# A two-layer decoder on one core: a split output product, staggered groups around three normalisations, ternary rounding between carry steps

**Trace summary.** How to read it: one execution, slowest core, us unless ns; L and a number is a source line. 1 busy time by engine, 2 the same in 40 slices (tenths; PEclk the granted TensorE clock), 3 DMA queues, 4 the chain that set the end, 5 groups by cost and what they waited for, 6 DMA issues and landing times. The chain is left out here.

```text
span 1001.7 us, 13198 instructions
## 1 busy us (share of the span) xinstructions
PE 854.8 (85%) x5450; PEld 547.5 (55%) x5453; DVE 509.1 (51%) x1043; ACT 372.5 (37%) x599; POOL 167.1 (17%) x111
## 2 busy tenths in 40 slices
PE   5999396899999889999879999747999999951836
PEld 3444146666666564448735777644476666640325
DVE  7033939467787221211524011724167877568675
ACT  2436522156556431110033111103336565632553
POOL 4910005100000000000130121897100000000000
PEclk9999699589999999999979999986969999995877
DMA  9000440200000020000130000000000000000002
GB/s 313 1 0 1 167 167 1 63 1 1 3 2 2 1 84 1 0 1 0 46 103 0 1 1 1 1 0 6 10 1 2 1 2 2 1 1 1 1 1 84
DMA packets 15885, 26.94 MB, mean 27 GB/s; under 512 B 1104, under 2 KB 11984, under 8 KB 15056
## 3 DMA queue, kind: packets, MB, share of 16 engines
q1 hardware_dynamic: 15312, 25.94, 7.4%
q0 software_dynamic: 512, 0.13, 0.1%
HBM read 23.88 MB, written 2.10 MB: 26 GB/s over the span
## 5 line engine op out<-in xcount | busy, mean ns | idle before, releaser
L708 DVE TENSOR_REDUCE arena<-ps 128x2 f32<-128x512 f32 x256 | 165.3, 687 | 103.8 <-PE ps L1201 103.5
L502 ACT ACTIVATE xn<-ps 128x512 f32<-128x512 f32 x256 | 139.4, 595 | 137.9 <-PE ps L1206 137.7
L1201 PE MATMUL ps<-arena 32*128 32x256 f32 x896 | 155.0, 439 | 5.3 <-DVE arena L708 2.2
L1131 PE MATMUL ps<-arena,wA 128*128 128x512 f32 x320 | 140.1, 600 | 16.7 <-DVE arena L685 16.7
L1206 PE MATMUL ps<-arena 32*128 32x256 f32 x896 | 141.2, 413 | 0.0
L1131 PEld LDWEIGHTS ps<-arena,wA 128*128 128x128 f32 x320 | 61.8, 194 | 93.9 <-issue 76.3
L1206 PEld LDWEIGHTS ps<-arena 32*128 32x128 f32 x896 | 93.0, 191 | 34.5 <-ACT xn L502 23.6
L1201 PEld LDWEIGHTS ps<-arena 32*128 32x128 f32 x896 | 104.8, 203 | 12.6 <-DVE arena L708 6.4
L372 POOL TENSOR_SCALAR rstd<-mv 128x4 f32<-128x4 f32 x24 | 6.3, 264 | 517.4 <-DVE mv L620 517.3
L1273 PE MATMUL ps<-arena,wB 128*128 128x512 f32 x192 | 82.6, 592 | 0.0
L1217 PE MATMUL ps<-xn,arena 128*32 128x256 f32 x1024 | 69.4, 389 | 0.0
(11 more groups left out here) (217 smaller groups left out, 1218.1 us busy)
## 6 DMA issues: line engine op xcount, KB each, us to landing
arena<-in_ctx_k SPq DMA_DIRECT2D x2, 2048.0 KB, 7.6
arena<-in_ctx_v SPq DMA_DIRECT2D x2, 2048.0 KB, 12.6
wA<-in_w_rglru SPq DMA_DIRECT2D x1, 2304.0 KB, 12.7
x<-in_x SPq DMA_DIRECT2D x4, 512.0 KB, 5.5
arena<-in_ctx_T SPq DMA_DIRECT2D x1, 2048.0 KB, 7.4
xn<-in_w SPq DMA_DIRECT2D x2, 1024.0 KB, 6.1
out_x<-x SPq DMA_DIRECT2D x4, 512.0 KB, 3.5
wB<-in_w_gate_up SPq DMA_DIRECT2D x1, 1536.0 KB, 11.9
```

The source lines that it names most:

```text
L502: nc.scalar.activation(probs[:, u % 2, :, h % 4, :], ps[:, bank, :].rearrange("p (k q) -> p k q", k=2), ACT.Exp, scale=DH ** -0.5 if n els ...
L708: nc.vector.tensor_reduce(A["m"][:, h // 8, :, h // 4 % 2, HP * (h % 4) + R_MAX], ps[:, bank, :].rearrange("p (q k) -> p q k", q=2), AX.X, ...
L1131: last = nc.tensor.matmul(ps[:, 2 * g + m, :], wt[:, k, m * P:(m + 1) * P], st[:, k, tok(g)], start=(i == 0), stop=(i == total - 1))
L1201: last = nc.tensor.matmul(ps[:, bank, qt * S:(qt + 1) * S], q[:, qt * P:(qt + 1) * P], k, start=True, stop=True)
```

**Old kernel.**

| what | value |
|---|---|
| time, median of 3 (lowest to highest) | 1004.19 us (1002.08 to 1004.26) |
| the profiled execution's own time, its span | 1003.46 us, 1001.7 us |
| busy: PE, DVE, ACT, POOL | 854.8, 509.1, 372.5, 167.1 us |
| granted clock of PE, mean | 0.917 |
| 129 to 150 us (both-direction output product): PE busy | 21.00 us |
| 150 to 190 us (second normalisation): PE busy, clock | 28.34 us, 0.83 |
| 455 to 510 us (down product, fourth normalisation): PE busy, clock | 46.18 us, 0.92 |
| 640 to 660 us (end of the states, product with Cm): PE busy, POOL busy | 16.17 us, 19.84 us |
| 660 to 690 us (fifth normalisation): PE busy, POOL busy, clock | 10.14 us, 23.49 us, 0.64 |
| 720 to 885 us (second attention): PE busy, clock | 160.99 us, 0.94 |

**Task.**

```python
x = x + L0_attn(ln(x))    # two gated linear recurrences, one forward, one backward in time
x = x + L0_xattn(ln(x))   # 16 heads of 16, keys and values are the context itself
x = x + L0_ffn(ln(x))     # silu(x @ Wg) * (x @ Wu) @ Wd, width 768
x = x + L1_attn(ln(x))    # u = gelu(x @ W_u + b_u) * sigmoid(x @ W_g + b_g); state space below
x = x + L1_xattn(ln(x))   # q, k, v projected, masked softmax over the context
x = x + L1_ffn(ln(x))     # int8 activations, ternary weights
# L0_attn
x = gelu((h_fwd @ Wo_fwd + bo_fwd + h_bwd @ Wo_bwd + bo_bwd) / 2 + identity) @ ld_W + ld_b + identity
# L1_attn, one step in time
s = s @ A.T + u_t @ Bm.T
y = s @ Cm.T + D
# the ternary weights of L1_ffn
gamma = mean(abs(w)) + EPS
wq = clip(round(w / gamma), -1, 1) * gamma
```

**Patch.**

- The output product of the two recurrences is issued in two passes, forward for four groups, then backward for four groups into the same sums.
- The bias rows of three blocks are added by GpSimd later, tile by tile, once the following stage has begun (`late_bias_row`).
- Down product, transposes and first gate product of the state space block are interleaved by group (`LN3_ORDER`); transposes and query product of the second attention likewise (`Q1_ORDER`).
- An attention's first scores wait for three groups of queries, not four.
- The values are no longer multiplied by the mask; the column of ones carries it instead.
- The rounding of the ternary weights moves from GpSimd to VectorE, a sixth of it behind every second of the carry steps.
- The last position of every four states is copied from the carries; two of the eight closing products and sums fall away.
- GpSimd issues the mask rows' DMAs ahead of `norm_scale(4)` and the clearing of the maxima.

```diff
+Q_PER_GROUP = (2, HG)
+Q1_ORDER = (("T", 0), ("T", 1), ("Q", 0), ("T", 2), ("Q", 1), ("T", 3), ("Q", 2), ("Q", 3))
+LN3_ORDER = (("N", 0), ("N", 1), ("T", 0), ("N", 2), ("T", 1), ("U", 0), ("N", 3), ("T", 2), ("U", 1), ("U", 2), ("T", 3), ("U", 3))
...
+            def late_bias_row(n, r, begun, every):
+                pool.wait_ge(ln_done, (n + 1) * NG)
+                for g in range(NG):
+                    pool.wait_ge(begun, every * (g + 1))
+                    for t in range(TG * g, TG * (g + 1)):
+                        last = nc.gpsimd.tensor_tensor(x[:, t, :], x[:, t, :], rows[:, r, :], ALU.add)
+                    last.then_inc(prebias, 1)
...
-            bias_row(1, R_WOUT, 8)
+            late_bias_row(1, R_WOUT, att[0]["P2_done"], 8)
             norm_scale(2)
             norm_scale(3)
-            bias_row(3, R_D, 12)
+            late_bias_row(3, R_D, wu_done, 1)
...
-            for g in range(NG):
...
-                nc.gpsimd.tensor_tensor(v, v, keep[:, tl].unsqueeze(2).broadcast_to([P, TG, H * HP]), ALU.mult).then_inc(v1_masked, 1)
-
-            for n, (wf, wb) in enumerate(((w1f, w1b), (w2f, w2b))):
...
-            pool.wait_ge(y_mm, NG)
-            pool.wait_ge(wtern_step, 6)
-            norm_scale(4)
-            nc.gpsimd.memset(slots(5)[:, 0:1024], 0.0).then_inc(m_zero, 1)
             pool.wait_ge(k1_done, HG * NG)
...
-            bias_row(4, R_PROJ, 16)
+            norm_scale(4)
+            pool.wait_ge(fin_mm, 6)
+            nc.gpsimd.memset(slots(5)[:, 0:1024], 0.0).then_inc(m_zero, 1)
+            late_bias_row(4, R_PROJ, att[1]["P2_done"], 8)
             norm_scale(5)
...
+            def ternary(step):
+                n, at = step // 3, step % 3
+                wf, wb = ((w1f, w1b), (w2f, w2b))[n]
+                if at == 0:
+                    dve.wait_ge(gamma_step, 2 * n + 2)
+                    nc.vector.tensor_scalar(wf, wf, qs[:, 12 + 3 * n:13 + 3 * n], -1.0, ALU.mult, ALU.max).then_inc(wtern_step, 1)
...
                         nc.vector.tensor_tensor(e, e, ps[:, bank, 0:KD * NB].rearrange("p (m b) -> p m b", m=KD), ALU.add).then_inc(mid_done, 1)
+                        if a % 2 == 0 and a // 2 - UP // 2 - 1 < 6:
+                            ternary(a // 2 - UP // 2 - 1)
...
-            for i in range(4):
+            s_end = sT.rearrange("p k (x j i) -> p k x j i", j=4, i=4)[:, :, :, :, 3]
+            for k in range(KD):
+                nc.vector.tensor_copy(s_end[:, k, :, 0:3], carry_j[:, k, :, 1:4])
+                last = nc.vector.tensor_copy(s_end[:, k, :, 3].rearrange("p (b n) -> p b n", b=NB), ends[:, k, :, 1:NBLK + 1])
+            last.then_inc(st_done, 1)
+            for i in range(3):
...
-            for g in range(NG):
-                pe.wait_ge(h_done, NG + g + 1)
-                features(g, None, None, wo_mm, [(wA[:, 3], U[0]), (wA[:, 7], U[1])])
+            for d in range(2):
+                for g in range(NG):
+                    if d == 0:
+                        pe.wait_ge(gate_done, 3 * NG + g + 1)
+                    pe.wait_ge(h_done, d * NG + g + 1)
+                    for m in range(KD):
+                        for k in range(KD):
+                            last = nc.tensor.matmul(ps[:, 2 * g + m, :], wA[:, 4 * d + 3, k, m * P:(m + 1) * P], U[d][:, k, tok(g)],
+                                                    start=(d == 0 and k == 0), stop=(d == 1 and k == KD - 1))
+                    if d == 1:
+                        last.then_inc(wo_mm, 1)
...
+            for kind, g in LN3_ORDER:
+                if kind == "N":
+                    pe.wait_ge(h_mul, 5 * NG + g + 1)
+                    tokens(g, w_dn, hT, 6, dn_mm)
+                elif kind == "T":
+                    pe.wait_ge(resid[2], g + 1)
+                    pe.wait_ge(ln_done, 3 * NG + g + 1)
+                    transposes(3, g)
+                else:
+                    pe.wait_ge(xnT_done, NG + g + 1)
+                    features(g, wA[:, 0], xn3T, wu_mm)
...
-            for i in range(4):
+            for i in range(3):
...
             for g in range(NG):
-                pe.wait_ge(st_done, 7 if g < 2 else 8)
+                pe.wait_ge(st_done, 6 if g < 2 else 7)
                 tokens(g, wA[:, 4], sT, KD, y_mm)
+            for kind, g in Q1_ORDER:
+                if kind == "T":
+                    pe.wait_ge(resid[3], g + 1)
+                    pe.wait_ge(ln_done, 4 * NG + g + 1)
+                    transposes(4, g)
+                    continue
+                pe.wait_ge(xnT_done, 2 * NG + max(g + 1, 2))
                 for c in range(HG):
-                    padded(g, c, qk_w[:, :, 0], xn4T, HG * (g % 2) + c, q1_mm)
+                    if 0 < g < NG - 1:
+                        pe.wait_ge(q_done[1], HG * (g - 1) + c + 1)
+                    padded(g, c, qk_w[:, :, 0], xn4T, HG * (g == NG - 1) + c, q1_mm)
```

More of the change, by code:

```diff
@@ L298, in decoder @@
             sem(n) for n in ("ends_zero", "loc_mm", "loc_done", "mid_mm", "mid_done", "carry_set", "fin_mm", "d_done", "st_done", "y_mm"))
-        k1_mm, v1_mm, v1_done, v1_masked, q1_mm = (
-            sem(n) for n in ("k1_mm", "v1_mm", "v1_done", "v1_masked", "q1_mm"))
+        k1_mm, v1_mm, v1_done, q1_mm = (
+            sem(n) for n in ("k1_mm", "v1_mm", "v1_done", "q1_mm"))
         h5_done, wsum_part, wsum_mm, gamma_step, wtern_step, f1_mm, f1_gelu, f2_mm, out_stored = (
@@ L374, in norm_scale, with bias_row @@
                     nc.gpsimd.tensor_tensor(rstd[:, tl], rstd[:, tl], mhalf[:, :], ALU.pow).then_inc(ln_rstd, 1)
-            def bias_row(n, r, count, also_norm=False):
+            def bias_row(n, r, count):
                 for g in range(NG):
@@ L380, in bias_row @@
                     row = rows[:, r, :].unsqueeze(1).broadcast_to([P, TG, D])
[L381 to L384, removed]
+                    nc.gpsimd.tensor_tensor(x[:, tl, :], x[:, tl, :], xn[:, tl, :], ALU.add).then_inc(prebias, 1)
+                    count += 1
+                    pool.wait_ge(prebias, count)
                     nc.gpsimd.tensor_tensor(x[:, tl, :], x[:, tl, :], row, ALU.add).then_inc(prebias, 1)
                     count += 1
+            def late_bias_row(n, r, begun, every):
[5 more added lines that the diff above has]
+                    last.then_inc(prebias, 1)
             norm_scale(0)
             pool.wait_ge(consts_loaded, 32)
-            bias_row(0, R_LD, 0, also_norm=True)
+            bias_row(0, R_LD, 0)
             nc.gpsimd.tensor_scalar(keep[:, :], mask_pt8[:, :], -1.0, 1.0, ALU.mult, ALU.add).then_inc(v_pads, 1)
@@ L403, in _ @@
             nc.gpsimd.memset(slots(6)[:, 0:1024], 0.0).then_inc(m_zero, 1)
-            bias_row(1, R_WOUT, 8)
+            late_bias_row(1, R_WOUT, att[0]["P2_done"], 8)
             norm_scale(2)
             norm_scale(3)
-            bias_row(3, R_D, 12)
+            late_bias_row(3, R_D, wu_done, 1)
             pool.wait_ge(loc_mm, 8)
             nc.gpsimd.memset(ends[:, :, :, 0:1], 0.0).then_inc(ends_zero, 1)
-            nc.gpsimd.memset(ATT[1]["v"][:, :, :, DH:DH + 1], 1.0).then_inc(v_pads, 1)
+            nc.gpsimd.tensor_copy(ATT[1]["v"][:, :, :, DH], keep[:, :].unsqueeze(2).broadcast_to([P, NT, H])).then_inc(v_pads, 1)
             nc.gpsimd.memset(ATT[1]["v"][:, :, :, DH + 1:HP], 0.0).then_inc(v_pads, 1)
-            for g in range(NG):
-                tl = slice(TG * g, TG * (g + 1))
-                pool.wait_ge(v1_done, 2 * (g + 1))
-                v = ATT[1]["v"][:, tl, :, :].rearrange("p t h e -> p t (h e)")
-                nc.gpsimd.tensor_tensor(v, v, keep[:, tl].unsqueeze(2).broadcast_to([P, TG, H * HP]), ALU.mult).then_inc(v1_masked, 1)
-            for n, (wf, wb) in enumerate(((w1f, w1b), (w2f, w2b))):
[L420 to L425, removed]
-            pool.wait_ge(y_mm, NG)
-            pool.wait_ge(wtern_step, 6)
-            norm_scale(4)
-            nc.gpsimd.memset(slots(5)[:, 0:1024], 0.0).then_inc(m_zero, 1)
             pool.wait_ge(k1_done, HG * NG)
@@ L526, in _ @@
                     nc.scalar.activation(silu_g[:, g, :], ps[:, 2 * g, :], ACT.Silu).then_inc(silu_done, 1)
-            for g in range(NG):
[L528 to L531, removed]
+            for kind, g in LN3_ORDER:
+                if kind == "T":
+                    transposed(3, xn3T, xnT_done, g)
+                elif kind == "U":
+                    act.wait_ge(wu_mm, g + 1)
+                    evac(gelu_u, g, ACT.Gelu, cols[:, C_BU:C_BU + 2], sem_done=wu_done)
             for g in range(NG):
@@ L550, in _ @@
                     if i:
-                        act.wait_ge(st_done, n - 1)
+                        act.wait_ge(st_done, n)
                     nc.scalar.activation(dP[:, :, 256 * h:256 * (h + 1)], ps[:, n, :].rearrange("p (m c) -> p m c", m=KD), ACT.Copy).then_inc(d_done, 1)
-            for g in range(NG):
-                transposed(4, xn4T, xnT_done, g)
-            for g in range(NG):
+            for kind, g in Q1_ORDER:
```

(49 more changed lines are left out.)

**Outcome.** Change in run time: -5.2%.

The changed kernel takes 950.33 us (median of 4 runs, 949.17 to 955.1) against 1003.33 us before (median of 4, 1002.08 to 1004.26). The ratio is 0.948, with a 95% interval of 0.945 to 0.951: 53.0 us, about 5%, faster. The profiled execution is the slowest of the four, 955.1 us with a span (first to last instruction) of 953.3 us, so the two traces show 48.4 of the 53.0 us.

A forecast was written before the change was run, and what follows sets the result against it. TensorE, busy for 85% of the span, was taken as the bound, with most idle time saved reaching the end. Terms: 14.5 + 9.5 - 8 + 8 + 22 - 1 = 45 us, so 959 us, 8 times in 10 between 949 and 969.

The forecast's parts named there:

- Output product: Output product of the recurrences: forward half fits into TensorE's 16.73 us wait for backward scans; next product starts 14.5 us earlier.
- Second normalisation: Second normalisation: without bias rows beside the 8.06 us scaling, and first scores not awaiting the last queries, 9.5 us gained.
- Fourth normalisation: Fourth normalisation: group 0's scaling stands behind group 1's sum, so TensorE waits before transposes of three groups; 8 us lost.
- the forecast's 13 us less the 9 us of before: Fourth normalisation: TensorE stands about 13 us before transposes of groups 0, 1, 2, where it idled about 9 us.
- Closing products: States to queries: two of eight closing products go, GpSimd stops holding VectorE up; product with Cm starts 8 us earlier.
- Product with Cm to the second attention: Fifth normalisation: 14.91 us wait for GpSimd's power goes, staggered queries hide most of 12.5 us of transposes; 22 us gained.
- Rounding between carry steps: Carry steps: the rounding on VectorE should fit between them; 1 us of loss allowed.
- The way to a slower kernel: Fourth normalisation: standing keeps TensorE at half clock through 48 us of down and gate products, doubling them: 1007 us; slower 0.02.

**Why the time fell by 53 us, where 45 were forecast.**

**The cause.** TensorE was the busy engine, and the change took 39.6 us of its idle time and 8.8 us of its busy time away, net of a part that added idle time. The largest single cause was the order of GpSimd's program: the rounding of the ternary weights had its inputs at 566 us, but stood behind a masking of values that came only at 630 us, and GpSimd's part of the fifth normalisation, the variance to the power -1/2, stood behind the rounding. TensorE waited 14.9 us there. With only these two loops of the kernel before exchanged, it took 985.1 us in place of 1002.7: 17.6 us, a third of the whole. Two more causes are each shown by a run: the output product split by direction, alone, 12.6 us (990.1 us); bias rows that no longer run beside the scaling of the second normalisation, 7.8 us in their stretch (put back alone, 961.3 in place of 950.3 us). The interleaving of down product, transposes and first gate product around the fourth normalisation works against these: with it undone alone, the kernel took 938.6 us.

**Output product: forecast 14.5 us, measured 13.6 in its stretch and, with the split alone, 13.5 by the spans.** The step was that the forward half fits into the 16.7 us of waiting for the backward scans. It holds; the forward half took 13.90 us and left 3.0 us of waiting. The backward half took 15.7 us, not 13.9, as its groups follow scans that come every 3.6 us (2.44 us each, behind a VectorE product of 1.20 us).

**Second normalisation: forecast 9.5 us, measured 10.0.** The step was that the scaling, 8.06 us beside GpSimd's bias rows, goes back to little, and that the scores start before the last queries. It holds: 1.98 us, and with the bias row put back 8.06 us again, which is 7.8 us of the stretch. The rest is a wait of 2.12 us for ScalarE ahead of the first scores, which is gone after the change, and stays gone with the bias row put back. The Trainium skill, SBUF — State Buffer, section Who interferes with whom, says that GpSimd and a VectorE instruction in a two-port mode exclude each other for a whole instruction, and counts `tensor_scalar`, the operation of this scaling, among those that can enter such a mode. The trace agrees: the scaling of four tiles stretched by 6.1 us while three adds of GpSimd took 7.1. The same section of the Trainium skill says that a VectorE instruction with one SBUF input outside those modes is not held up; the trace of before agrees, as a sum with a PSUM operand took 1.22 us beside the rounding and 1.22 us without it.

**Fourth normalisation: forecast 8 us lost, measured 10.4.** The step was that the scaling of a group stands behind the sum of the next one, so that TensorE waits 4.4 us before the transposes of each of three groups. It waited 4.53 us three times. The term that was too small is the waiting: the forecast's 13 us less the 9 us of before leave 4 us, and 4 more for the half clock. Of the 10.4 us measured, 6.2 are idle time (15.0 against 8.8 us: the three waits, and one of 1.40 us for a copy ahead of the last gate products that the forecast left out) and 4.3 are work that took longer (TensorE busy for 79.1 against 74.8 us). The transposes behind a wait ran at a granted clock of 0.50, 8 of them in 1.94 us in place of 1.04. The fuller comparison is with all four groups of each kind issued together and the bias rows still late: 77.2 against 94.0 us, so the order cost 16.8 us. The forecast put nothing down for the late bias rows here, which gave 6.4 us (83.6 to 77.2): it took this normalisation's scaling as one of 1.35 us without them, but the last of the four had taken 7.45 us beside them, and takes 1.38 us without. So the net loss came near the forecast in part by luck: a larger cost stands against a gain that the forecast left out.

**Closing products: forecast 8 us, measured 8.0.** Two of eight products fall away, 3.2 us (13.9 to 10.7, the rounding already off); the rest, 18.7 to 13.9 with the two loops of GpSimd exchanged, is put to VectorE's sums, for which TensorE had waited and which no longer run beside the rounding: six with both inputs in SBUF took 14.5 us beside it, and 1.09 us each while GpSimd stood idle.

**Product with Cm to the second attention: forecast 22 us, measured 23.1.** The step was that the 14.9 us of waiting go and that interleaving hides most of 12.5 us of transposes. The first holds. The second was mis-assigned: the interleaving by itself gave 4.1 us (with transposes and query products issued kind by kind again, 51.6 in place of 47.5 us). Of the rest, 12.2 came with the rounding moved ahead, and 6.9 stayed with the order undone. These are put, by argument, mostly to GpSimd's powers in this normalisation: the first now starts 6.9 us behind the start of the product with Cm, where with the loops exchanged it started 14.1 us behind it. Up to 0.9 us may be the earlier start of the scores. That the 22 us came out near is luck as far as its second part goes.

**Rounding between carry steps: forecast 1 us lost, measured none.** Each pass took VectorE about 1.25 us; the carry steps stayed at 92.3 us. That VectorE does it is not what helped: with the rounding put back on GpSimd, without the masking in front, the kernel took 953.5 us, within the spread of the changed one, and the stretches were the same to 0.1 us.

**The terms together.** Those measured in the traces come to 44.4 us (13.6 + 10.0 - 10.4 + 0.1 + 8.0 + 23.1), against a forecast sum of 45; the single terms were off by up to 2.4 us either way, so part of that nearness is chance. What the forecast left out are the stretches that the change hardly touches: both attentions and the last block came out 5.2 us shorter in this trace, at a higher granted clock, and the gate products ahead of the output product ended 1.2 us later, which makes the 48.4 us of the traces. The last 4.6 us lie between the profiled execution, 955.1 us, and the median, 950.3, and no trace of the changed kernel shows them; the mean granted clock of the profiled execution was 0.945, and 0.950 in the other three. The way to a slower kernel, half clock through all down and gate products, did not come: the granted clock of that stretch was 0.93.

**What to carry to other kernels.**

Look at what stands in front of a late instruction in its own engine's program, not only at that engine's speed: the cheapest move here was to exchange two loops on the engine that was busy for 17% of the span. Stagger groups only where the hand-over of a group is ready when its turn comes; here the scaling of group g stands behind the sum of group g+1, so the stagger cost 16.8 us where that sum needs a product of 10.4 us that is issued in between, and gave 4.1 us where all four products were issued ahead. Keep GpSimd's adds in SBUF away from VectorE's scaling when TensorE waits for it.

**What the runs showed of the hardware that was not expected.**

Stretches with the same products took different times from one trace to another, with TensorE's granted clock. The last block took 111.1 us at a mean of 0.72 before and 109.0 us at 0.75 after. Windows of the kernel before, first attention, second attention and last block:

```profile
182.20:372.20 190.00, 181.72 (x1857) 125.33 (x1858) 118.43 (x232) 93.88 (x176) 5.25 (x8) 0.94 0.06 20
720.00:890.60 170.60, 162.59 (x1761) 109.77 (x1761) 115.27 (x221) 87.39 (x169) 5.04 (x8) 0.94 0.01 3
890.60:1001.70 111.10, 57.58 (x302) 35.64 (x305) 82.69 (x239) 51.48 (x64) 0.21 (x1) 0.72 0.06 20
```

The same two attentions and last block in the changed kernel:

```profile
159.90:347.80 187.90, 179.65 (x1857) 124.20 (x1857) 118.73 (x232) 95.87 (x178) 16.39 (x24) 0.95 0.06 21
674.70:844.30 169.60, 161.57 (x1762) 108.72 (x1762) 115.02 (x221) 88.26 (x170) 16.21 (x24) 0.95 0.01 3
844.30:953.30 109.00, 56.51 (x305) 35.23 (x305) 82.64 (x239) 51.49 (x64) 0.19 (x1) 0.75 0.06 20
```

Over all eight traces the second attention took 166.6 us (clock 0.97) to 170.8 us (0.94). That spread is as large as one of the smaller terms, so such a term is read from its own stretch and not from the total. What decides which clock an execution gets there stays open, and with it whether the 5.2 us of both attentions and the last block belong to the change. The three traces of the kernel before and of its two variants show 170.6 us and about 111 for the last block; of the five of the changed kernel and its variants, four show 166.6 to 169.6 and about 109, and one 170.8 and 111.1.

Also not expected: GpSimd took 7.16 and 7.10 us for passes over 2048 elements a partition that VectorE did in 1.28 and 1.22 us, a factor of 5.6 to 5.8. The first pass on GpSimd, with the two loops exchanged, and on VectorE, in the changed kernel:

```profile
568.24 7.16 POOL L415 TENSOR_SCALAR xn<-xn,qs 128x2048 f32<-128x2048 f32 x1
```

```profile
565.95 1.28 DVE L760 TENSOR_SCALAR xn<-xn,qs 128x2048 f32<-128x2048 f32 x1
```

The Trainium skill, GPSIMD Engine Reference, section Engine selection, calls GpSimd's rate with one input roughly line rate; these passes, with two operations each, were far from it, and the measurement decides. That cost nothing where the masking did not stand in front: with the two loops exchanged, some 40 us of rounding on GpSimd ran beside carry steps that took 92.5 us, against 92.4 before.
